# Chunk stage of a two-layer recurrent block: the memories' chain ahead of the third softmax, tile 0 divided in its middle, no warming matmuls before the first output

## What was changed

VectorE's program starts with the seven links, divides tile 0 after the fifth link (`c == NT`, c counted from 0) instead of after the seventh, spreads the first sequence's memories, and only then does tile 2's maximum and difference. TensorE no longer runs the 24 small matmuls (48 instructions) between tile 1's values and tile 0's output rows. The programs of ScalarE, GpSimd and the queues are as before.

```diff
-WARM_UPS = (46, 8, 24, 24)
+WARM_UPS = (46, 8, 24)
...
             ins.then_inc(z["chunk_o_done"], 1)
             if t == 1:
-                keep_clock(e, m, 5, WARM_UPS[3])
                 output_rows(0)
             if t >= 1:
                 project(t - 1)
...
-        soften(2)
         steps = m["steps"].rearrange("p (c s) (n e r) -> p c s n e r", c=2, n=NT, r=R0)
         prod = m["mprod"][:].rearrange("p s (e r) -> p s e r", e=DH0)
         for c in range(NC0 - 1):
             link(e.tensor_tensor(prod, m["starts"][:, :, c, :].unsqueeze(2).broadcast_to((P, NB, DH0, R0)),
                                  steps[:, c % 2, :, c // 2], ALU.mult))
             link(e.tensor_reduce(m["starts"][:, :, c + 1, DH0:R0], prod, AX.X, ALU.add))
-        output(0)
+            if c == NT:
+                output(0)
         spread_memory(e, m, 0).then_inc(z["chunk_mem0_ready"], 1)
+        soften(2)
         for t in range(1, TT):
             if t + 2 < TT:
                 soften(t + 2)
```

## The program it belongs to

```python
def chunk_step(M, qkv):
    qi, ki, vi = qkv
    scores = jnp.einsum('bhid,bhjd->bhij', qi, ki) * scale
    scores = jnp.where(mask, -jnp.inf, scores)
    attn = jax.nn.softmax(scores, axis=-1)
    attn_out = jnp.einsum('bhij,bhjd->bhid', attn, vi)
    mem_out = jnp.einsum('bhid,bhde->bhie', qi, M)
    chunk_out = attn_out + 0.1 * mem_out
    ...
    M, _ = jax.lax.scan(t_step, M, kv)
    return (M, chunk_out)
...
return out @ Wo.T          # then x = x + s * gate, and the next layer's norms
```

## The kernel as it stood

| | |
|---|---|
| time, median of 3 runs | 575.93 us (575.54 to 576.0) |
| the profiled execution | 574.72 us |
| its span, slowest core | 572.9 us |
| PE busy | 519.5 us (91%) |
| DVE busy | 466.0 us (81%) |
| ACT busy | 353.1 us (62%) |
| mean granted TensorE clock, by core | 0.962 to 0.976 |

### Its profile

How to read it: one execution, slowest core, us unless ns; L and a number is a source line. 1 busy time by engine, 2 the same in 40 slices (tenths; PEclk the granted TensorE clock), 3 DMA queues, 4 the chain that set the end, 5 groups by cost and what they waited for, 6 DMA issues and landing times.

```text
span 572.9 us, 12552 instructions; the slowest of 8 cores (566.9 to 572.9 us)
## 1 busy us (share of the span) xinstructions
PE 519.5 (91%) x4856; PEld 419.0 (73%) x4880; DVE 466.0 (81%) x866; ACT 353.1 (62%) x838; POOL 230.6 (40%) x159
## 2 busy tenths in 40 slices
PE   7979799999968987699999989889899999989796
PEld 7869799999956675366776656668766767666686
DVE  5999999999999787988888966568888888866353
ACT  3837676767542555577777666657387678746342
POOL 1015376342252645546554420426554455501111
PEclk8979899999997998899999999999999999989899
DMA  6992100000002000000000002000100000000001
GB/s 193 211 304 96 46 21 1 2 1 2 2 1 84 12 1 9 20 20 20 20 20 20 2 20 84 2 0 12 28 10 20 20 21 20 20 2 1 1 1 37
DMA packets 13404, 20.18 MB, mean 35 GB/s; under 512 B 3097, under 2 KB 8610, under 8 KB 13346
## 3 DMA queue, kind: packets, MB, share of 16 engines
q1 hardware_dynamic: 13346, 19.38, 12.3%
HBM read 13.81 MB, written 0.52 MB: 25 GB/s over the span
## 4 chain that ended last, share of the span: by engine, by line
PE 41%; DVE 13%; ACT 8%; issue 6%; POOL 1%; ACTq 0%; DVEq 0%; POOLq 0%
PE bank L1345 6%; PE bank L1076 6%; PE bank L740 4%; ACT early L1508 4%; PE bank L1774 3%; PE bank L1375 2%; PE bank L1348 2%; PE bank L732 2%; PE bank L1417 2%; PE bank L1331 2%; DVE nmax L1652 2%; PE bank L1394 2%; PE bank L1362 1%; PE bank L1782 1%; PE bank L1094 1%
## 5 line engine op out<-in xcount | busy, mean ns | idle before, releaser
L1508 ACT ACTIVATE early<-bank,nmax 128x512 f32<-128x512 f32 (+3 forms) x128 | 66.2, 525 | 79.6 <-PE bank L1076 40.0
L624 PE MATMUL bank<-w,turned 128*128 128x128 f32 x576 | 73.6, 283 | 3.1 <-issue 3.1
L624 PEld LDWEIGHTS bank<-w,turned 128*128 128x128 f32 x576 | 70.6, 199 | 4.2 <-issue 3.2
L1652 DVE TENSOR_REDUCE nmax<-bank 128x2 f32<-128x1024 f32 (+1 forms) x64 | 51.2, 821 | 26.4 <-PE bank L1348 26.2
L472 ACT ACTIVATE turned<-bank,b 128x256 f32<-128x256 f32 x144 | 56.6, 480 | 22.0 <-PE bank L611 22.0
L765 POOL TENSOR_TENSOR work<-work,sint 128x512 f32<-128x512 f32 x28 | 37.2, 1344 | 74.6 <-ACT work L750 74.6
L113 POOL TENSOR_TENSOR nrm<-nrm,minus_half 128x16 f32<-128x16 f32 x16 | 58.9, 3684 | 4.5 <-DVE nrm L774 3.2
L565 POOL TENSOR_TENSOR acc<-acc,ys 128x256 f32<-128x256 f32 x32 | 26.9, 841 | 59.8 <-ACT ys L482 59.6
L1605 POOL TENSOR_TENSOR early<-v,rsum 128x512 f32<-128x512 f32 x16 | 27.2, 1701 | 54.5 <-DVE rsum L1659 54.5
L611 PE MATMUL bank<-xH,w1H 128*128 128x256 f32 x144 | 43.7, 304 | 0.0
L1076 PE MATMUL bank<-early 128*64 128x512 f32 (+3 forms) x256 | 41.5, 445 | 0.4 <-DVE kL L106 0.4
(11 more groups left out here) (290 smaller groups left out, 1470.0 us busy)
## 6 DMA issues: line engine op xcount, KB each, us to landing
v2s<-v SPq DMA_DIRECT2D x30, 130.0 KB, 2.3
w_raw<-in_w SPq DMA_DIRECT2D x3, 768.0 KB, 10.2
w<-in_w SPq DMA_DIRECT2D x3, 768.0 KB, 7.9
early<-early SPq DMA_DIRECT2D x8, 128.0 KB, 3.1
wqkv_raw<-in_wqkv SPq DMA_DIRECT2D x1, 768.0 KB, 5.5
turned<-in_wqkv SPq DMA_DIRECT2D x1, 768.0 KB, 4.8
x<-in_x SPq DMA_DIRECT2D x2, 256.0 KB, 4.0
woT<-in_woT SPq DMA_DIRECT2D x1, 512.0 KB, 9.4
```

The costliest lines, as they stand in the source:

```text
L624: ins = e.matmul(m["bank"][:, 4 + i % 2, n * P:(n + 1) * P], m["hact"][:, i % 2, f, n * P:(n + 1) * P], m["w2"][:, x, f, :], start=(f == 0 ...
L1508: ins = e.activation(m["p1"][:, h, KOFF[k]:KOFF[k] + KLEN[k]], m["bank"][:, FS + h, AT[k]:AT[k] + KLEN[k]], ACT.Exp, bias=m["nmax"][:, p % ...
L1652: ins = e.tensor_reduce(m["nmax"][:, p % 2, k, :], m["bank"][:, FS:FS + 2, AT[k]:AT[k] + KLEN[k]], AX.X, ALU.max, negate=True)
```

## Forecast, written ahead of the run

The prediction took the kernel, where the change acts, as bound by VectorE first, then TensorE. It summed 575.9 + 0.5 (later output rows) + about 1.7 (clock) = 578.1 us, range 575.8 to 580.2.

## On the chip

The kernel needs nearly the same time, 0.38% more.

| | before | changed |
|---|---|---|
| median, compared in alternation | 575.69 us | 577.72 us |
| ratio, 95% interval | 1 | 1.0038 (1.0027 to 1.0049) |
| profiled execution | 574.72 us | 577.94 us |
| its span, slowest core | 572.9 us | 576.2 us |
| spans of the eight cores | 566.9 to 572.9 us | 572.5 to 576.2 us |

Some executions of either kernel were disturbed and are not in the ratio. The changed kernel is slower by 0.38%, about 2.2 us.

A forecast was written before the change was run, and what follows sets the result against it.

The forecast's parts named there:

- The permuted work on VectorE: VectorE's total work stays the same, only permuted, so tile 2's difference ends near 183.1, where tile 3's maximum began.
- The wait on ScalarE: On ScalarE, tile 2's exponential stands ahead of the copies of tile 1's turned weights, holding tile 1's values until about 185.3.
- Tile 0's output rows 0.5 us later: On TensorE, tile 1's values take 1.04 us, so tile 0's output rows start near 186.4 instead of 185.93.
- The loss by the clock: After TensorE's idle gap from 180.8 to 185.3, a stretch at clock 0.50 of 3.5 to 6.5 us loses 1.7 to 3.2.
- Every microsecond of TensorE is on the path: Where the half-clock stretch was expected, TensorE's time is all on the path, so 1.7 to 3.2 us are lost.

## Looking back

### Why the prediction was right in its total, and which of its steps missed

**The main cause.** The time rose by 2.2 us (ratio 1.0038) because VectorE now makes tile 2's softmax difference last, while ScalarE, whose order was not changed, still does tile 2's exponential ahead of the copies of tile 1's weights. TensorE stood empty for 4.25 us, and from about 1 us before the end of that gap its granted clock was 0.50 for 10.2 us. With those copies, and tile 0's output that follows them, put ahead of the exponential and nothing else changed, the kernel took 0.9945 of the time before, 5.4 us less than the changed kernel. VectorE's order alone, with the warming kept, was the dear part: ratio 1.0081, 4.7 us more. Taking out the 24 small matmuls alone (the warming, which keeps TensorE busy ahead of tile 0's output rows) gave 0.998 (0.9955 to 1.0004), about 1.2 us less and not clear of noise.

**The permuted work on VectorE: right.** The forecast was that the moved pair of operations only changes its place, so that tile 2's difference ends about 10.8 us into the stage instead of 2.7. It ended 10.7 us in (at 183.44 us of the span; the stage is counted from VectorE's first memset, at 172.77).

**The wait on ScalarE: right.** Tile 1's values were forecast to start some 13.0 us into the stage, and started 12.8 us in. By the Trainium skill, page "TensorE: Matmul & The Clock Gate", section "Architectural detail: the array is 16× 32×32, not 1× 128×128", ScalarE's queue is strictly first in, first out. The trace agrees: the copies at 184.43 stayed behind an exponential that waited 8.73 us, though their own input had been made by TensorE before 179.

**Tile 0's output rows 0.5 us later: too small.** They came 1.1 us later (+14.6 us into the stage against +13.5). The step counted tile 1's values at full clock, 1.04 us; the clock was already down and they took 1.90.

**The loss by the clock: mis-sized.** The forecast was a half-clock stretch of 3.5 to 6.5 us that costs 1.7 to 3.2 us, and the sum took 1.7. It drew on an idle stretch of TensorE ahead of the stage, which it read as about 2.4 us; in the trace of the kernel before that idle time is 2.97 us, and the half-clock stretch that followed lasted 6.8 us. For a longer gap the sum still took the low end of the range. The stretch was 10.2 us on all eight cores. From tile 0's to tile 1's output rows it took 7.1 us instead of 4.0, a loss of 3.1, besides the 0.9 on the values. The whole stage became 4.3 us longer on the slowest core, where 2.2 had been forecast. With the empty wait filled by 34 small matmuls the kernel took 0.9991 of the time before, so the clock's price at the end is about 2.7 us (1.0038 less 0.9991), more than the whole slowdown. The Trainium skill, page "TensorE: Matmul & The Clock Gate", section "HAM oscillation — how this bites in real kernels", describes matmul bursts that restart at the half rate after each wait for a transfer. Here the wait was for ScalarE, and the trace agrees: 0.50 behind the gap of 4.25 us.

**Why the total came out all the same: in part luck.** The forecast of 578.1 us met the measured 577.72 because the undersized clock term was balanced by something that it did not contain. In the profiled pair, the slowest core spent 1.5 us less from the first local projection, where the next layer's work begins, to the end of the span than the slowest core of the kernel before. The core before had a half-clock stretch near 509 us that the other did not have at the same work. TensorE's timeline and the windows (stretch, its us, busy us of PE, PEld, DVE, ACT, POOL, granted clock, DMA, GB/s) show it, first before, then changed:

```profile
507.28 0.44 PE L1345 MATMUL bank<-qH,kH 64*128 64x384 f32 x2 [1.55 <-ACT early L1508]
...
513.42 0.36 PE L1331 MATMUL bank<-wv1H,nH 128*128 128x256 f32 x1
```

```profile
508.00:513.00 5.00, 5.00 (x34) 4.01 (x34) 0.96 (x1) 3.19 (x8) 0.00 (x0) 0.66 0.01 3
```

```profile
511.95 0.44 PE L1345 MATMUL bank<-qH,kH 64*128 64x384 f32 x2 [1.55 <-ACT early L1508]
...
516.62 0.36 PE L1331 MATMUL bank<-wv1H,nH 128*128 128x256 f32 x1
```

```profile
511.00:516.00 5.00, 3.99 (x36) 2.89 (x36) 2.33 (x3) 2.91 (x10) 0.00 (x0) 1.00 0.00 0
```

From the matmuls of L1345 to those of L1331 the same work took 6.14 us before and 4.67 in the changed kernel, which is the 1.5 us.

The metric is the slowest of eight cores, and before it was such a core. From the local projection to the end the eight cores took 351.6 to 354.5 us before and 352.0 to 353.1 in the changed kernel. Nor is it the slowest core alone: the mean span of the eight cores, over the executions of which the ratios are made, was 571.2 and 571.4 us in two sets of the kernel before and 574.0 in the changed one, 2.6 to 2.7 more, while in the profiled pair the stage took 4.2 us longer on the average core. Why the later stretches fell more favourably is open; no run isolates it. The profiled pair differs by 3.2 us and the medians by 2.0, so this balance varies from execution to execution.

**"Every microsecond of TensorE is on the path": right.** From tile 1's output rows to the local projection both kernels took 28.7 to 28.8 us on the slowest core; nothing of the delay was made up inside the stage.

### What to carry to other kernels

When an operation is moved later on one engine, look up what waits for its result on the next engine, and what stands behind that in the same queue: an untouched program can turn the move into a stall of work that does not need the result. Here a reordering of VectorE paid only after ScalarE's order followed it (from 1.0038 to 0.9945). Look also at where warming matmuls stand: 24 of them behind an empty 4.2 us ran mostly at half clock, 4.86 us instead of 2.80, and the kernel was at 1.0081 with them and at 1.0038 without, while 34 inside the gap kept the clock on seven of eight cores. In the old order, taking out 2.8 us of warming was worth about 1.2 at the end; on the slowest profiled core a new half-clock stretch took 1.4 us back.

### What the runs showed of the hardware that was not expected

In the old order without the warming, with only 1.2 us of idle time ahead of tile 1's values, TensorE still fell to 0.50 again 10.5 to 12.4 us into the stage on six of eight cores; a stretch of 3.4 to 6.8 us followed the first one, which had ended 7 to 9 us into the stage. In another run of the same program two cores had no second stretch. So a short idle time is not enough to say that the clock will hold; what else decides it was not isolated here.

The changed kernel with 34 small matmuls in the gap kept the clock on seven cores and lost it for 10.2 us on the eighth, where the first half-clock stretch had come earlier, tile 3's scores ended about 2.5 to 3.5 us sooner, and 3.06 us of the following wait were left without matmuls. Where the half-clock stretches fall differs between the cores of one run, so filling of a fixed count covers a gap on some cores and not on others.
